# A loop over 16 heads written out as 60 steps in a row, on every engine of a linear-attention and mixture-of-experts kernel

## The chip, the cores and the metric

The kernel runs on one core of a Trainium2 chip. The metric is the device time of one execution in microseconds (us). The five engines of the core run instruction streams of their own and meet only at semaphores: TensorE (PE, with its weight loads shown as PEld), VectorE (DVE), ScalarE (ACT), GpSimd (POOL) and SyncE (SP, which issues DMAs here).

## The reference

The input is one sequence of 2048 tokens with 256 channels. Two blocks are added to it, each behind a layer norm:

- an attention block of the gated delta rule: 16 key heads of 128, 32 value heads of 128 (two for each key head), a causal convolution of four taps over q, k and v, and a state of 128 x 128 for each value head that is carried from token to token;
- a mixture of 8 experts, two for each token, with a capacity for each expert.

The core of the first block, which the change touches:

```python
q, k, v, z = jnp.split(qkvz, [KEY_DIM, 2 * KEY_DIM, 2 * KEY_DIM + VAL_DIM], axis=-1)
mixed = silu(causal_conv(concat([q, k, v]), conv_w))
q = _l2norm(q); k = _l2norm(k)          # q, k repeated for the two value heads

def step(state, ts):
    q_t, k_t, v_t, g_t, b_t = ts
    state = state * g_t[..., None, None]
    kv_mem = jnp.einsum('bhk,bhkv->bhv', k_t, state)
    delta = b_t[..., None] * (v_t - kv_mem)
    state = state + jnp.einsum('bhk,bhv->bhkv', k_t, delta)
    o_t = jnp.einsum('bhk,bhkv->bhv', q_t, state)
    return (state, o_t)
...
core = core * silu(z)
return jnp.einsum('bsv,hv->bsh', core, W_out)
```

## The kernel before

The program has three parts, each a block in which every engine has its own stream. The first (to L312) normalizes the input, transposes it and makes the gates of all heads. The second (`part2`, L318 to L1429) is the attention block. The third (`part3`, from L1432) adds the result to the input, routes the tokens and runs the experts.

In `part2` the tokens of a head are cut into 16 chunks of 128, and four chunks make a group of 512 tokens. An item `it = (h, k)` is group k of key head h; 16 heads with 4 groups make 64 items. Each item goes through four stages, and the stages of four successive items run side by side, which makes a software pipeline: one step works on the first stage of item i1, the second of i2 = i1 - 1, the third of i3 and the fourth of i4.

1. i1: projection to q, k and v (`pe_project`, L460), convolution and activation (`pool_taps`, `dve_conv`, `act_tanh`). For the first group of a head also the load of its weights by SP (L421) and their splitting in two parts by ACT (`act_wsplit`, L434) and DVE (`dve_wsplit`, L440).
2. i2: POOL prepares `g_m` (`pool_gm`, L587), from which PE makes the decays (`pe_decay`, L714) and ACT takes their exponential (L722); transposes of k, q and v; the triangular matrix and its inverse in ten stages of small matmuls (`pe_inv`, L853 to L893).
3. i3: the scan over the four chunks with the state (`pe_ks` L917 to `dve_state` L985), and the projection to z (`pe_z`).
4. i4: output transposes (L1029), gating and the output projection (`pe_out`, L1053).

The order of the work on each engine is written out by hand in `pe_step`, `act_step`, `dve_step`, `pool_step` and `sp_step`. In PE's order a step begins with L714 and ends with the last stage of the inverse, L893. ACT's step begins with the weight split at L434 (only where the item is the first of a head) and the exponential at L722, and ends with L840.

`steps` (L1372) calls the step function of an engine: four steps with constants that fill the pipeline, then a loop `Fori(0, NK - 1)` of 15 rounds with four steps in each, then three steps with constants that empty it. The loop runs on each engine by itself, with a counter in a register and a branch back at its end (L1380). The four steps of a round have i2 = (h, 3), (h+1, 0), (h+1, 1) and (h+1, 2).

Each semaphore counts up over the whole part, so the value to wait for is linear in the item's number (`count`, L54). Within the loop `h` is the register, and the wait needs an add ahead of it (in `wait`, L70). Where a first round could wait for zero, POOL and PE use `wait_apart` (L75 to L84), which adds a wait on a semaphore that was reached long before (`conv_loaded`, `zeroed`). Weights, gates and normalizations of a head are addressed with `bass.ds(head(it), 1)`, a slice whose place comes from the register.

Of the kernel before, what the change touches and what calls it, by code (L numbers as in the profile page):

```python
# [30 lines left out]
NK, RV = 16, 2  # L31
# [286 lines left out]
def part2(nc, scope, sem, sb, bank, env):  # L318
# [1053 lines left out]
    def steps(eng, step):  # L1372

        step(eng, (0, 0), None, None, None)
        step(eng, (0, 1), (0, 0), None, None)
        step(eng, (0, 2), (0, 1), (0, 0), None)
        if step is dve_step:
            dve.wait_ge(env["slots_zeroed"], 16 * env["NZERO"])
        step(eng, (0, 3), (0, 2), (0, 1), (0, 0))
        with eng.Fori(0, NK - 1) as h:  # L1380
            for k in range(NG, 2 * NG):
                step(eng, (h, k), (h, k - 1), (h, k - 2), (h, k - 3))
        h, k = NK - 1, NG - 1
        step(eng, None, (h, k), (h, k - 1), (h, k - 2))
        step(eng, None, None, (h, k), (h, k - 1))
        step(eng, None, None, None, (h, k))

    with nc.Block() as block:
        @block.sync
        def _(sp):  # L1390
            sp.dma_start(conv_all[:, :, :, :], conv_heads).then_inc(s["conv_loaded"], 16)
            steps(sp, sp_step)

        @block.tensor
        def _(pe):
            pe.wait_ge(s["zeroed"], 2)
            steps(pe, pe_step)

        @block.scalar
        def _(act):  # L1400
            steps(act, act_step)
# [447 lines left out]
```

## Time and profile before

| What | Value |
|---|---|
| Time, median of 3 runs (lowest to highest) | 3348.38 us (3336.51 to 3354.11) |
| The profiled execution, its own time | 3341.09 us |
| Span of its profile, first to last instruction | 3339.4 us |
| Mean granted TensorE clock in it | 0.942 |
| Instructions executed | 116149 |
| HBM traffic | 47.44 MB read, 16.78 MB written |

The span lies 1.7 us below the execution's own time. "Busy" of an engine is the time in which at least one of its work instructions ran; adds on registers, branches, semaphore waits and the issue of DMAs don't count. "Issue" is named where an engine was idle and no other engine's work or transfer explains it. A granted clock of 1.00 is TensorE's level of 2.4 GHz and 0.50 its level of 1.2 GHz; a value between is a mean over a stretch.

### The profile page before, as it was taken

What the parts mean: (1) busy time and instruction counts of PE and PEld (TensorE: products, weight loads), DVE (VectorE), ACT (ScalarE), POOL (GpSimd) and SP (SyncE); (2) the same over time, 40 slices, a digit from 0 to 9 for tenths busy, and PEclk for the clock granted to TensorE, in tenths of its full rate; (3) what the DMA queues carried; (4) which work ended last, traced back from release to release, by engine and by line L of the source; (5) the groups of instructions that cost most, each with busy time, mean ns of one, the idle gap of its engine ahead of it and who ended that gap; (6) DMA issues with size and microseconds to landing.
All of it is one profiled execution on the core that took longest, in us unless ns stands there. A gap on an engine that the chain in (4) does not pass through costs nothing. (4 is left out here: it accounts for less than half of the span.)

```text
span 3339.4 us, 116149 instructions
## 1 busy us (share of the span) xinstructions
PE 2861.2 (86%) x43962; PEld 2328.4 (70%) x43962; DVE 2330.8 (70%) x4885; ACT 1400.0 (42%) x4111; POOL 1884.9 (56%) x2484
## 2 busy tenths in 40 slices
PE   4699898989899998989899999899989898629993
PEld 2577777777777777777777777777777777417883
DVE  3788787878778787878787878788778787421112
ACT  2354444444444444444444444444444444201110
POOL 2766566666666666656565666666656565240003
PEclk9799999999999999999998999999999999759997
DMA  2000000000000000000000000000000000032222
GB/s 104 8 6 3 16 2 15 3 13 5 13 6 13 6 12 6 12 6 12 6 12 6 12 6 12 6 11 7 3 16 2 16 3 6 23 127 83 82 75 91
DMA packets 44209, 72.10 MB, mean 22 GB/s; under 512 B 3952, under 2 KB 32752, under 8 KB 42992
## 3 DMA queue, kind: packets, MB, share of 16 engines
q1 hardware_dynamic: 35312, 50.59, 4.8%
q8 instruction: 384, 6.29, 0.8%
q0 software_dynamic: 3072, 8.39, 0.8%
q10 hardware_dynamic: 5248, 5.24, 0.4%
q14 instruction: 193, 1.58, 0.2%
HBM read 47.44 MB, written 16.78 MB: 19 GB/s over the span
## 5 line engine op out<-in xcount | busy, mean ns | idle before, releaser
L950 ACT ACTIVATE u_sb<-bank,k_g 128x128 f32<-128x128 f32 x512 | 168.4, 367 | 357.2 <-PE bank L943 356.6
L490 ACT ACTIVATE raw<-bank 128x512 f32<-128x512 f32 x256 | 152.4, 595 | 368.4 <-PE bank L460 368.4
L629 POOL TENSOR_SCALAR k_p<-k_ss 128x4 f32<-128x4 f32 x64 | 12.9, 202 | 455.8 <-ACT junk L613 455.8
L664 POOL TENSOR_SCALAR k_d<-k_n,gate 128x128 f32<-128x128 f32 x512 | 262.9, 532 | 0.0
L935 DVE SCALAR_TENSOR_TENSOR resid<-bank,gate,v_n 128x128 f32<-128x128 f32 x512 | 161.2, 343 | 132.1 <-PE bank L917 108.1
L587 POOL TENSOR_TENSOR g_m<-upto,g_hl 128x1024 fp32r<-128x1024 f32 x128 | 250.0, 1974 | 2.2
L1053 PE MATMUL bank<-gated,wo_sb 128*128 128x512 f32 x512 | 247.0, 605 | 0.9 <-issue 0.9
L550 DVE SCALAR_TENSOR_TENSOR v_s<-raw,conv_w,v_s 128x512 f32<-128x512 f32 x256 | 242.9, 968 | 3.5 <-POOL v_s L542 1.2
L460 PE MATMUL bank<-x_hi,w_hi 128*128 128x512 f32 x512 | 225.5, 440 | 10.8 <-DVE w_lo L440 7.2
L985 DVE SCALAR_TENSOR_TENSOR state<-state,gate,bank 128x128 f32<-128x128 f32 x512 | 165.2, 333 | 84.9 <-PE bank L969 82.3
L768 DVE TENSOR_TENSOR blk_t<-a_t,m 32x256 f32<-32x256 f32 x256 | 220.9, 863 | 4.8
L540 POOL TENSOR_SCALAR tap<-raw,conv_w 128x512 f32<-128x512 f32 x256 | 216.3, 845 | 0.0
L969 PE MATMUL bank<-u_sb,k_d 128*128 128x128 f32 x1024 | 203.3, 300 | 5.6 <-issue 3.9
L1808 POOL DMA_INDIRECT y_g<-expert_rows,get_u x32 | 30.3, 947 | 310.8 <-DMA expert_rows<-y_sb 301.3
L460 PE MATMUL bank<-x_lo,w_hi 128*128 128x512 f32 x512 | 202.7, 396 | 0.0
L460 PE MATMUL bank<-x_hi,w_lo 128*128 128x512 f32 x512 | 202.2, 395 | 0.0
L917 PE MATMUL bank<-state,k_s 128*128 128x128 f32 x1024 | 199.3, 298 | 0.0
L969 PEld LDWEIGHTS bank<-u_sb,k_d 128*128 128x128 f32 x1024 | 159.6, 196 | 49.6 <-issue 38.7
L943 PE MATMUL bank<-resid,inv_t 128*128 128x128 f32 x1024 | 193.1, 302 | 0.4 <-DVE resid L935 0.4
L542 POOL TENSOR_TENSOR v_s<-v_s,tap 128x512 f32<-128x512 f32 x128 | 185.4, 1449 | 10.7
L960 ACT ACTIVATE o_q<-bank,q_e 128x128 f32<-128x128 f32 x512 | 160.6, 368 | 33.6 <-PE bank L926 19.3
L979 PE MATMUL bank<-u_sb,attn 128*128 128x128 f32 x1024 | 161.9, 282 | 4.9 <-issue 4.2
(263 smaller groups left out, 8309.1 us busy)
## 6 DMA issues: line engine op xcount, KB each, us to landing
w_sb<-w SPq DMA_DIRECT2D x16, 1024.0 KB, 9.0
w_sb<-w_heads SPq DMA_DIRECT2D x16, 512.0 KB, 4.2
slot_rows<-oacc SPq DMA_DIRECT2D x5, 1024.0 KB, 8.0
d_sb<-slot_rows SPq DMA_DIRECT2D x8, 640.0 KB, 10.5
expert_rows<-y_sb ACTq DMA_DIRECT2D x8, 640.0 KB, 8.6
w_sb<-w_heads SPq DMA_DIRECT2D x16, 256.0 KB, 3.1
wo_sb<-w_out SPq DMA_DIRECT2D x16, 256.0 KB, 2.6
x_all<-x SPq DMA_DIRECT2D x4, 512.0 KB, 5.1
```

The source lines that it names most:

```text
L460: last = pe.matmul(bank[0][:, :], w[:, t, cols], x[:, t, tokens], start=(n == 0), stop=(n == len(terms) - 1))
L540: pool.tensor_scalar(tap1[:, :], raw[:, j, 1:1 + GT], conv_w[:, j, 1:2], 1.0, ALU.mult, ALU.mult).then_inc(s["tap1_done"], 1)
L542: pool.tensor_tensor(conv_out(it, j), conv_out(it, j), tap1[:, :], ALU.add).then_inc(s["taps_done"], 1)
L550: dve.scalar_tensor_tensor(out=conv_out(it, j), in0=raw[:, j, k:k + GT], scalar=conv_w[:, j, k:k + 1], in1=conv_out(it, j), op0=ALU.mult, ...
L587: pool.tensor_tensor(g_m[:, n, :, :], upto[:, :].unsqueeze(1).to_broadcast([P, NU, T]), g_hl[:, n, g_of(it) * NU:(g_of(it) + 1) * NU].unsq ...
L664: last = pool.tensor_scalar(k_d[:, ring(it, 2), c, r, :], k_n[:, c, :], gate2[:, 0, g_of(it) * GC + c, r:r + 1], 1.0, ALU.mult, ALU.mult)
L768: last = dve.tensor_tensor(blk_t[rows, :, :], a_t[rows, :, rows], every(m16)[rows], ALU.mult)
L917: pe.matmul(scan_cols(r, 0), keys(it, c), state[:, r, :], start=True, stop=True).then_inc(s["ks_ready"], 1)
L943: pe.matmul(scan_cols(r, 1), inv_t[:, ring(it, 2), c * RV + r, :], resid[:, r, :], start=True, stop=True).then_inc(s["tr_ready"], 1)
L950: act.activation(u_sb[:, r, :], scan_cols(r, 1), ACT.Copy, scale=k_g[:, ring(it, 2), c, r:r + 1]).then_inc(s["u_ready"], 1)
L969: pe.matmul(scan_cols(r, 2), k_d[:, ring(it, 2), c, r, :], u_sb[:, r, :], start=True, stop=True).then_inc(s["ktu_ready"], 1)
L1053: last = pe.matmul(bank[2 + m][:, :], wo_sb[:, r, m * P:(m + 1) * P], gated[:, r, :], start=(r == 0), stop=(r == RV - 1))
```

## The change

`Fori` becomes a Python `for` over the same 15 heads. The builder then calls the step functions 60 times instead of four, with whole numbers for `h`, on all five engines.

```diff
@@ steps(eng, step), L1377
         if step is dve_step:
             dve.wait_ge(env["slots_zeroed"], 16 * env["NZERO"])
         step(eng, (0, 3), (0, 2), (0, 1), (0, 0))
-        with eng.Fori(0, NK - 1) as h:
+        for h in range(NK - 1):
             for k in range(NG, 2 * NG):
                 step(eng, (h, k), (h, k - 1), (h, k - 2), (h, k - 3))
         h, k = NK - 1, NG - 1
```

With a whole number for `h`, `count` returns a whole number, `wait` waits for a constant, `wait_apart` leaves out its add and its second wait (L78), and `bass.ds(head(it), 1)` has a fixed place.

What moves on PE at the loop's beginning, after the last matmuls of the fourth step (a row is a line of the kernel, its instruction, the tiles and the size; L1380 is the loop's own):

```order
 L893 MATMUL bank<-inv_t,pw 64x64 x8
-L1380 UNCONDITIONAL_BRANCH
-L1380 ISA
-L70 REGISTER_ALU
-L714 MATMUL bank<-g_m,after_r 128x512 x2
-L70 REGISTER_ALU
-L714 MATMUL bank<-g_m,after_r 128x512 x2
-L70 ISA
-L70 REGISTER_ALU
+L714 MATMUL bank<-g_m,after_r 128x512 x4
 L595 MATMUL bank<-ident,k_s 128x128 x4
```

The matmuls stay as they are and in their order; the register instructions between them and the branch into the loop are gone.

On PE at the end of a round, where the loop goes back to the rows above:

```order
 L893 MATMUL bank<-inv_t,pw 64x64 x8
-L1380 REGISTER_ALU
-L1380 COMPARE_AND_BRANCH
+L714 MATMUL bank<-g_m,after_r 128x512 x4
+L595 MATMUL bank<-ident,k_s 128x128 x4
+L1029 MATMUL bank<-ident,o_s 128x128 x4
```

The counter's add and the branch are gone; the first rows of the next step follow in the stream.

On ACT at the loop's beginning, where the weight split of the next head stands first in a round:

```order
 L840 ACTIVATE inv_t<-bank 64x8x64
-L1380 UNCONDITIONAL_BRANCH
-L1380 ISA
-L70 ISA
-L434 ACTIVATE w_hi<-w_sb 128x2x128
-L70 ISA
-L70 REGISTER_ALU
-L70 ISA
-L722 ACTIVATE decay<-bank 128x512
```

These rows stood once in the program and ran 15 times; the changed program has the split and the exponential once for each head and step, with nothing between them but their waits.

## Rows read from the trace of the kernel before

**Rows 1.** The page's busy times over the whole span.
```profile
PE 2861.2 (86%) x43962; PEld 2328.4 (70%) x43962; DVE 2330.8 (70%) x4885; ACT 1400.0 (42%) x4111; POOL 1884.9 (56%) x2484
```

**Rows 2.** Busy time in a stretch, with its columns: the whole loop.
```profile
core 0: us, PE busy (x) PEld busy (x) DVE busy (x) ACT busy (x) POOL busy (x), PEclk, DMA share, GB/s
...
224.70:2811.60 2586.90, 2343.64 (x39843) 1919.18 (x39841) 2066.77 (x4232) 1239.41 (x3690) 1661.59 (x2155) 0.97 0.03 9
```

**Rows 3.** Waits: who waited for what, us in total, times, longest.
```profile
ACT w_hi L434 <- issue: 42.1, 14, 3.7
...
PE bank L853 <- issue: 88.8, 88, 1.9
...
PE bank L714 <- issue: 49.5, 14, 4.4
```

**Rows 4.** Timeline of PE around one jump: start, length, instruction, idle before.
```profile
1424.19 1.14 PE L893 MATMUL bank<-inv_t,pw 64*64 64x64 f32 x16
1429.78 0.79 PE L714 MATMUL bank<-g_m,after_r 128*128 128x512 f32 x1 [4.45 <-issue]
```

**Rows 5.** Timeline of ACT around the same jump.
```profile
1429.40 0.42 ACT L434 ACTIVATE w_hi<-w_sb 128x256 fp32r<-128x256 f32 x1 [3.44 <-issue]
```

**Rows 6.** Timeline of PE where the loop is left.
```profile
2810.52 1.14 PE L893 MATMUL bank<-inv_t,pw 64*64 64x64 f32 x16
2811.59 1.19 PE L714 MATMUL bank<-g_m,after_r 128*128 128x512 f32 x4
```

**Rows 7.** Line L1380, the loop's branches: ns shortest/median/longest, first and last start.
```profile
L1380 PEldq COMPARE_BRANCH  x15: 83/3655/5047, 393.9 to 2810.7; - x15
...
L1380 DVEq COMPARE_BRANCH  x15: 55/63/74, 394.3 to 2811.4; - x15
...
L1380 ACTq COMPARE_BRANCH  x15: 40/45/50, 395.0 to 2811.8; - x15
```

**Rows 8.** DMA queues of instructions: packets, MB, share of 16 engines.
```profile
q8 instruction: 384, 6.29, 0.8%
...
q14 instruction: 193, 1.58, 0.2%
```

**Rows 9.** Stretches right after the jump of rows 4.
```profile
1429.80:1433.50 3.70, 3.70 (x13) 2.95 (x14) 0.42 (x1) 2.11 (x8) 0.00 (x0) 0.50 0.03 9
```

**Rows 10.** The 14 pairs of steps around a jump: the last and the sum.
```profile
2598.40:2687.80 89.40, 78.27 (x1329) 64.13 (x1328) 68.97 (x142) 41.72 (x124) 55.22 (x74) 0.96 0.05 15
sum 1249.90, PE 1112.13 PEld 912.96 DVE 968.13 ACT 584.92 POOL 775.23; mean PE 79.44 PEld 65.21 DVE 69.15 ACT 41.78 POOL 55.37
```

**Rows 11.** The 15 pairs of the other two steps of a round: the first and the sum.
```profile
265.20:350.70 85.50, 78.64 (x1329) 64.37 (x1329) 68.88 (x145) 40.69 (x122) 55.43 (x70) 0.96 0.01 3
...
sum 1255.60, PE 1155.80 PEld 944.23 DVE 1028.36 ACT 612.89 POOL 830.09; mean PE 77.05 PEld 62.95 DVE 68.56 ACT 40.86 POOL 55.34
```

**Rows 12.** Single steps: the fourth, the loop's first and last, one within it.
```profile
183.60:224.70 41.10, 39.15 (x666) 32.02 (x664) 33.29 (x69) 20.28 (x60) 27.00 (x36) 0.96 0.01 3
224.70:265.20 40.50, 37.97 (x667) 31.05 (x665) 36.02 (x72) 21.43 (x65) 29.86 (x38) 1.00 0.03 9
2770.70:2811.60 40.90, 37.74 (x667) 30.94 (x665) 34.27 (x71) 20.17 (x60) 26.40 (x31) 1.00 0.03 9
...
1517.80:1557.40 39.60, 37.82 (x667) 30.86 (x665) 35.68 (x73) 20.77 (x62) 28.40 (x35) 1.00 0.01 2
```

**Rows 13.** Waits of SP's queue.
```profile
SPq L1013 <- PE bank L1053: 1695.8, 15, 115.7
SPq L426 <- DVE w_lo L440: 895.6, 16, 86.6
```

**Rows 14.** Timeline of POOL around its jump of the same round.
```profile
1415.70 1.27 POOL L542 TENSOR_TENSOR v_s<-v_s,tap 128x512 f32<-128x512 f32 x1
1416.93 3.75 POOL L587 TENSOR_TENSOR g_m<-upto,g_hl 128x1024 fp32r<-128x1024 f32 x2
```

## Prediction

> **What bounds the kernel now.** I began with the page's busy times: TensorE (PE) works in 86% of the span, VectorE and ScalarE less [rows 1]. The loop over heads, whose 15 rounds of four steps are what the change rewrites, fills 2586.9 of the 3339.4 us [rows 2], so a step costs 43.1 us there. Everything outside it is untouched.
>
> Next I read the waits, for idle time that no engine's work explains ("issue"). PE stops 14 times, 49.5 us in all, before L714, the first matmuls of a step, and ScalarE (ACT) 14 times, 42.1 us, before L434, its first work in a loop round [rows 3]. Fourteen is the number of times that a loop of 15 rounds goes back. The timelines show one such place: PE's last L893 ends at 1425.3 us and L714 starts at 1429.78, after 4.45 us of issue idle [rows 4]; ACT has 3.44 us of it at the same place [rows 5]. When the loop is left instead, at 2811.6 us, the same two lines follow each other with no idle [rows 6]. The branch's own rows say what the engine did: PE's compare-and-branch takes 83 ns at its shortest, 3655 ns in the median and 5047 ns at most [rows 7]. ACT's branch row is short (45 ns), so its stop stands behind the branch. I take both to be the fetch of the loop's first instructions. That fits the instruction queues: 6.29 and 1.58 MB were fetched [rows 8] for 116149 executed instructions, 68 bytes each, so hardly any executed instruction was kept from round to round.
>
> A stop costs more than its idle time. In the 3.7 us after it PE runs at a granted clock of 0.50, the level of 1.2 GHz, where it had stood idle before [rows 9]. And ACT, behind its own stop, splits the weights late.
>
> So I compare steps. A pair of steps, one that ends in the jump back and one that starts behind it, takes 1249.9 / 14 = 89.3 us; the other two steps of a round take 1255.6 / 15 = 83.7 us [rows 10, 11]. The same kinds of step without a jump stand in the trace once each: the loop's very first step, 40.5 us, and its very last, 40.9 us, together 81.4 us, both at full clock [rows 12].
>
> **The change, part by part.**
>
> *The 14 jumps go.* From below: PE's idle time alone, 49.5 us [rows 3], if the half clock and the late ACT come back in another way. From above: 14 x (89.3 - 81.4) = 110 us, if every such pair becomes like the two single rows. Between them: 14 x (89.3 - 83.7) = 78 us, if the pair becomes like an average pair of the other two steps; those have half-clock stretches too (0.96 in the first such pair [rows 11]), and nothing excludes them here. I take **100 us**, nearer to the rows of the very same steps.
>
> *Register arithmetic goes.* Most waits of the loop have an add of their own on their engine, and POOL's have a second wait (on `conv_loaded`, long reached). Straight code of this kind runs already: the fourth step, written with constants, takes 41.1 us against 40.9 us for the loop's last step with registers [rows 12]. Taken plainly that is 0.2 us a step against the change, 60 x 0.2 = 12 us. But PE ran the straight one at 0.96 of its clock and was busy for 1.4 us longer (39.15 against 37.74 us); without that it is 1.2 us shorter, 60 x 1.2 = 72 us for the change. I take **zero**, nearest to the plain rows: a register add runs while PE's array still works on what was issued. If that cover is missing, the 12 us come back; the 72 us stay as an end.
>
> *Constants in head numbers* (`bass.ds(h, 1)` becomes a fixed slice, on SP's three DMAs per head and the copies of gates and convolution weights) go with this. SP's issues stand in waits for PE and VectorE, 1695.8 and 895.6 us in all [rows 13], so a shorter issue gains nothing. No instruction of work changes place on any engine.
>
> *More code.* The loop body becomes 60 steps in a row. For PE, VectorE and ACT no more is fetched than now, as the 68 bytes per instruction say. POOL differs: its jump costs nothing visible today (L542 ends at 1416.97 us, L587 starts at 1416.93 [rows 14]), so I take it to fetch nothing there, and it will have to. POOL is busy for 27.0 of 41.1 us in the straight step [rows 12], so I put this at zero: its 14 us of slack cover it.
>
> **Sum.** The profiled execution took 3341.1 us (span 3339.4). 3341 - 100 = **3241 us**. The median of the three runs is 3348.4, 0.2% over the profiled execution, so this is about 3% below either. What PE waits for next are its instructions inside a step: 88.8 us in 88 stops at L853, the small matmuls of the inverse [rows 3], which the change doesn't remove as such.
>
> **Rivals.**
>
> *B: the stops inside the steps go too* (faster still). A straight stream with fewer instructions could be fetched far enough ahead. For it: a step within the loop ran in 39.6 us, PE at full clock [rows 12]. Against it: the stops at L853 are there in code that is straight within a round. If 60 of 64 steps lose them, 88.8 x 60/64 = 83 us more: 3158 us. The Trainium skill, Runtime: NRT & Kernel Launch, "Instruction fetch mechanics", says that crossing a 16 KiB block of instructions is mostly hidden; by that rule the L853 stops would not be there, and the trace has them.
>
> *C: no change.* The stop is not the jump's: something else, late at the end of every fourth step, holds PE and ACT, and holds them in straight code as well. Then only the branch instruction goes. At PE's shortest branch row, 83 ns, that is 14 x 0.08 = 1 us: 3340 us. For it: ACT's and VectorE's branch rows are short (45 and 63 ns [rows 7]). Against it: no stop at the loop's exit [rows 6], and none ahead of the loop's first step, whose predecessor is the straight one of 41.1 us. The Trainium skill, Advanced Engine Details and Errata, "Control Flow Timing", gives a compare-and-branch about 108 ns; by it this rival would be the forecast. PE's rows up to 5047 ns speak against it.
>
> *D: slower.* POOL now has to fetch its stream, and stops like ACT does today, 42.1 / 14 = 3.0 us, once a step just ahead of `g_m` (L587), for which PE's L714 waits. If all of it is exposed in 60 steps: 180 us lost, 3341 - 100 + 180 = 3421 us. It outweighs the gain from 100 / 60 = 1.7 us of exposed stop per step. For it: POOL's loop shows no stop now [rows 14]. Against it: POOL's slack of 14 us a step, and the straight fourth step, where POOL ran fetched code and the step took 41.1 us.
>
> **How the numbers follow.** Forecast 0.75, B 0.12, C 0.07, D 0.06. Range: the forecast's own ends are 3341 - 49.5 = 3292 us (idle time alone), and 3241 - 72 = 3169, say 3170 us (straight step corrected for the clock). C, D and most of B lie outside, about 2 in 10. A measurement of this kernel can tell about 0.5% from no change, here 3332 to 3365 us around the median; forecast and B lie wholly below that: faster 0.87, same 0.07 (C), slower 0.06 (D).
>
> **What would show it.** In the changed kernel's waits "PE bank L714 <- issue" and "ACT w_hi L434 <- issue" should be gone or a few us, with no branch rows from the loop. The four kinds of step should be alike, 40 to 42 us, the pairs around a former jump no longer than the others, and the granted clock over the 60 steps above 0.97. L853's issue waits should stay within 60 to 110 us: near zero means B. A wait of PE's L714 for POOL's `g_m`, or issue waits on POOL, of over 1.7 us a step mean D. PE idle at the start of every fourth step with no branch means C, and the reading of the jump would be wrong.

## The result, and the profile after

| | Before | Changed kernel |
|---|---|---|
| Median of 4 runs each (lowest to highest), us | 3346.68 (3336.51 to 3354.11) | 3134.72 (3132.82 to 3134.93) |
| Ratio of the times, 95% interval | | 0.9367 (0.9342 to 0.9393) |
| The profiled execution: time, span, us | 3341.09, 3339.4 | 3134.93, 3133.2 |
| Mean granted TensorE clock | 0.942 | 0.961 |

The changed kernel is faster by 212 us, twice the 100 us of the forecast, and its time lies 35 us below the lower end of the range. The direction was right; one step of the sum failed.

The page's busy times and the two instruction queues, after (before: [rows 1, 8]):

```profile
span 3133.2 us, 107579 instructions
...
PE 2781.2 (89%) x43962; PEld 2255.5 (72%) x43962; DVE 2387.5 (76%) x4885; ACT 1398.5 (45%) x4111; POOL 1918.3 (61%) x2484
...
q8 instruction: 343, 5.62, 0.8%
...
q14 instruction: 132, 1.08, 0.1%
```

Busy time in the stretch of the 60 steps, with the columns of [rows 2]:

```profile
226.00:2607.20 2381.20, 2261.30 (x39843) 1844.07 (x39841) 2125.67 (x4233) 1238.20 (x3690) 1696.05 (x2155) 1.00 0.03 9
```

Against [rows 2] the stretch is 2586.90 - 2381.20 = 205.7 us shorter, so the gain is made there. It has two parts. PE's idle time fell from 2586.90 - 2343.64 = 243.3 to 2381.20 - 2261.30 = 119.9 us: 123 us. And PE's busy time fell by 2343.64 - 2261.30 = 82 us, with the same 39843 matmuls: the granted clock rose from 0.97 to 1.00, so the stretches at the level of 1.2 GHz are nearly gone. No idle time is seen in that second part, yet it is 40% of the gain.

PE's waits in the changed kernel (us in total, times, longest):

```profile
PE bank L853 <- DVE blk L773: 69.5, 64, 2.9
...
PE bank L853 <- issue: 24.8, 40, 1.5
PE bank L714 <- DVE oacc L1060: 13.7, 54, 0.7
PE bank L714 <- POOL g_m L587: 10.8, 1, 10.8
```

Against [rows 3], the stop of L714 for issue (49.5 us) is gone. In its place stand short waits for VectorE's sums (13.7 us in 54 times). The stop of ACT's L434 (42.1 us) is gone as well. What was not forecast is the second row: the stops at L853, the small matmuls of the inverse, fell from 88.8 us in 88 times to 24.8 in 40.

PE's timeline where the loop used to go back (start, length, engine, line; compare [rows 4]):

```profile
1495.80 0.92 PE L893 MATMUL bank<-inv_t,pw 64*64 64x64 f32 x13
1496.98 0.70 PE L714 MATMUL bank<-g_m,after_r 128*128 128x512 f32 x2 [0.27 <-DVE oacc L1060]
...
1497.83 0.70 PE L714 MATMUL bank<-g_m,after_r 128*128 128x512 f32 x2 [0.15 <-DVE oacc L1060]
```

And ACT's there (compare [rows 5]):

```profile
1496.80 0.58 ACT L840 ACTIVATE inv_t<-bank 64x512 f32<-64x512 f32 x1
1497.28 0.41 ACT L434 ACTIVATE w_hi<-w_sb 128x256 fp32r<-128x256 f32 x1
```

PE's 4.45 us of issue idle have become 0.27 us, with a named engine behind it, and ACT goes on without a gap.

The sums of the pairs of steps, over the same steps as in [rows 10, 11]: first the 14 pairs around a place where the jump was, then the 15 others.

```profile
sum 1111.20, PE 1056.38 PEld 862.45 DVE 996.58 ACT 582.43 POOL 791.39; mean PE 75.46 PEld 61.60 DVE 71.18 ACT 41.60 POOL 56.53
...
sum 1190.50, PE 1129.84 PEld 920.15 DVE 1058.90 ACT 614.19 POOL 848.53; mean PE 75.32 PEld 61.34 DVE 70.59 ACT 40.95 POOL 56.57
```

A pair takes 1111.20 / 14 = 79.4 and 1190.50 / 15 = 79.4 us. The former places of the jump can't be told from the others any more. But the others have become shorter too, from 83.7 us, where the change was expected to leave them as they were. This is the first sign of where the second 100 us come from.

A look inside the inverse shows it. One group of 64 small matmuls (64 rows of the trace; the program writes 32 matmuls, and each has two rows) before:

```profile
1458.68 0.43 PE L853 MATMUL bank<-t,a_t 32*32 32x32 f32 x26
1460.18 0.54 PE L853 MATMUL bank<-t,a_t 32*32 32x32 f32 x38 [1.07 <-issue]
```

The same group in the changed kernel:

```profile
1524.32 1.07 PE L853 MATMUL bank<-t,a_t 32*32 32x32 f32 x64
```

Before, PE ran 26 of the 64 and then stood for 1.07 us in the middle of the group, where the program has neither a wait nor a register instruction. After, the 64 run through.

Last, the control instructions themselves, on PE's queue and on the line of `wait` (operation, times, shortest / median / longest ns). Before:

```profile
L70 PEldq EVENT_SEMAPHORE  x1173: 51/51/1486, 81.8 to 2871.3; - x196
L70 PEldq ALU_OP  x1140: 32/32/36, 223.9 to 2801.9; - x190
L70 PEldq FUSED_REGOPS  x60: 37/37/48, 224.5 to 2649.9; - x60
...
L84 PEldq EVENT_SEMAPHORE  x600: 51/51/51, 242.9 to 2810.2; - x150
```

After:

```profile
L70 PEldq EVENT_SEMAPHORE  x1443: 51/51/1487, 81.2 to 2667.3; - x181
```

With the 600 adds of L82 and the waits of L79 (3 before, 63 after), PE executed 3576 control instructions of waits before and 1506 after: 2070 fewer, or 34.5 a step. By their rows they last 32 to 51 ns each in the median.

### The profile page after: what moved, and what is told of

It reads as the page before. It is cut to its first block and busy times, and to the rows that moved or that the text cites. A ratio compares the mean times of both kernels' runs of the same rounds, so it can differ in the third digit from the quotient of the medians.

```text
span 3133.2 us, 107579 instructions
## 1 busy us (share of the span) xinstructions
PE 2781.2 (89%) x43962; PEld 2255.5 (72%) x43962; DVE 2387.5 (76%) x4885; ACT 1398.5 (45%) x4111; POOL 1918.3 (61%) x2484
## 3 DMA queue, kind: packets, MB, share of 16 engines
q8 instruction: 343, 5.62, 0.8%
q14 instruction: 132, 1.08, 0.1%
## 5 line engine op out<-in xcount | busy, mean ns | idle before, releaser
L550 DVE SCALAR_TENSOR_TENSOR v_s<-raw,conv_w,v_s 128x512 f32<-128x512 f32 x256 | 318.1, 1262 | 2.4
L587 POOL TENSOR_TENSOR g_m<-upto,g_hl 128x1024 fp32r<-128x1024 f32 x128 | 266.7, 2104 | 2.5 <-POOL g_hl L581 0.4
L460 PE MATMUL bank<-x_hi,w_hi 128*128 128x512 f32 x512 | 226.4, 442 | 10.7 <-DVE w_lo L440 7.2
L969 PE MATMUL bank<-u_sb,k_d 128*128 128x128 f32 x1024 | 194.1, 292 | 1.1 <-ACT u_sb L950 1.0
L542 POOL TENSOR_TENSOR v_s<-v_s,tap 128x512 f32<-128x512 f32 x128 | 185.8, 1451 | 10.7
L943 PE MATMUL bank<-resid,inv_t 128*128 128x128 f32 x1024 | 185.4, 293 | 3.3 <-issue 1.6
L1756 DVE TENSOR_SCALAR h_t<-bank 128x320 f32<-128x320 f32 x64 | 31.4, 491 | 182.6 <-PE bank L1650 182.6
## 6 DMA issues: line engine op xcount, KB each, us to landing
d_sb<-slot_rows SPq DMA_DIRECT2D x8, 640.0 KB, 10.8
```

Source lines behind the costliest of these rows:

```text
L460: last = pe.matmul(bank[0][:, :], w[:, t, cols], x[:, t, tokens], start=(n == 0), stop=(n == len(terms) - 1))
L542: pool.tensor_tensor(conv_out(it, j), conv_out(it, j), tap1[:, :], ALU.add).then_inc(s["taps_done"], 1)
L550: dve.scalar_tensor_tensor(out=conv_out(it, j), in0=raw[:, j, k:k + GT], scalar=conv_w[:, j, k:k + 1], in1=conv_out(it, j), op0=ALU.mult, ...
L587: pool.tensor_tensor(g_m[:, n, :, :], upto[:, :].unsqueeze(1).to_broadcast([P, NU, T]), g_hl[:, n, g_of(it) * NU:(g_of(it) + 1) * NU].unsq ...
L943: pe.matmul(scan_cols(r, 1), inv_t[:, ring(it, 2), c * RV + r, :], resid[:, r, :], start=True, stop=True).then_inc(s["tr_ready"], 1)
L969: pe.matmul(scan_cols(r, 2), k_d[:, ring(it, 2), c, r, :], u_sb[:, r, :], start=True, stop=True).then_inc(s["ktu_ready"], 1)
```

## The experiments

Two theories were set against each other. **One: the jumps.** All of the gain comes from the loop's going back, on PE and ACT. **Two: jumps and control instructions.** The jumps give about what was forecast, and PE's register instructions and second waits cost the rest, where they stand ahead of small matmuls. Behind them were the questions which engine's loop matters and what sets the price of a control instruction. Each diff is against the changed kernel unless it says otherwise. "Before" is the kernel before in the same series of runs; the intervals are 95%.

### Registers kept, no jump back

```diff
-        for h in range(NK - 1):
-            for k in range(NG, 2 * NG):
+        with eng.Fori(0, 2, 2) as h:
+            for k in range(NG, (NK - 1) * NG):
                 step(eng, (h, k), (h, k - 1), (h, k - 2), (h, k - 3))
+        h = NK - 2
+        for k in range(NG, 2 * NG):
+            step(eng, (h, k), (h, k - 1), (h, k - 2), (h, k - 3))
```

The loop has one round of 56 steps, so all their waits and addresses still go through a register, and nothing goes back.

> 56 of the 60 steps stand in a row with no jump back, but keep the register arithmetic and the second waits on every engine. Two theories on the part of the gain that the forecast did not have (205 us in the loop against 100). Theory R (register instructions): they use up PE's instruction stream and cause the stops at L853 and the half clock behind them, about 94 us; the jumps cost about 111 us as their own pairs of steps showed. Then this kernel takes about 3134.7 + 94 x 56/60 = 3222 us, with L853 issue stops of about 80 us and steps of 41 to 42 us. Theory J (jumps): all 205 us come from the jumps, whose after-effects last through the whole round. Then it takes 3135 to 3150 us, with L853 issue stops near 25 us and steps of 39 to 40 us.

3245.21 us against 3338.13 before, ratio 0.9726 (0.9655 to 0.9797). So without the jumps 93 us are gained, and the register instructions hold back another 3245.21 - 3134.72 = 110 us, more than the 94 of Theory R. Its waits, and its 60 steps:

```profile
PE bank L853 <- issue: 75.6, 80, 1.9
```

```profile
225.10:2722.70 2497.60, 2310.62 (x39842) 1890.52 (x39841) 2070.96 (x4230) 1237.44 (x3691) 1673.77 (x2155) 0.98 0.03 9
...
580.50:589.60 9.10, 7.04 (x282) 6.21 (x276) 6.41 (x16) 3.42 (x12) 8.49 (x13) 1.00 0.02 4
589.60:597.00 7.40, 7.40 (x82) 6.47 (x81) 6.42 (x11) 2.80 (x8) 5.44 (x7) 0.54 0.01 2
```

In the loop's stretch the jumps are worth 2586.9 - 2497.6 = 89.3 us, and the registers 2497.6 - 2381.2 = 116.4 us. The stops at L853 are nearly all there. The last two rows, and the timeline of the same place, show what they drag behind them:

```profile
584.07 0.26 PE L853 MATMUL bank<-blk_t,blk 32*32 32x32 f32 x6 [0.50 <-issue]
...
584.58 0.61 PE L979 MATMUL bank<-u_sb,attn 128*128 128x128 f32 x4
...
588.63 0.37 PE L853 MATMUL bank<-blk,pt 32*32 32x32 f32 x19 [1.56 <-issue]
...
592.09 1.06 PE L979 MATMUL bank<-u_sb,attn 128*128 128x128 f32 x4
```

Two stops, of 0.50 and 1.56 us, come 4.6 us apart at full clock. From 589.6 us on PE is busy without a gap for 7.4 us, at 0.54 on average (the level of 1.2 GHz), and the same four matmuls of L979 take 1.06 instead of 0.61 us. Against the changed kernel the 116.4 us are 187.0 - 119.9 = 67 us more of idle time, 75.6 - 24.8 = 51 of it at L853, and 2310.6 - 2261.3 = 49 us more in which PE is busy with the same matmuls.

### Three rounds: two jumps

```diff
-        for h in range(NK - 1):
-            for k in range(NG, 2 * NG):
+        with eng.Fori(0, 3) as r:
+            h = r * 5
+            for k in range(NG, 6 * NG):
```

> A loop of three rounds with five heads each: two jumps back in place of 14, register arithmetic kept. Theory R: about 3222 + 2 x 8 = 3238 us, steps without a jump 41 to 42 us. Theory J: 205 / 14 = 14.7 us a jump, so 3135 + 29 = 3164 us, with steps of 39 to 40 us from one to two heads behind a jump on.

3266.55 us, ratio 0.979 (0.9708 to 0.9872): 28 us above the time of Theory R, 103 above that of Theory J. PE's L714 stops twice for 6.1 us in all, ACT's L434 twice for 4.8 us. That is (3266.55 - 3245.21) / 2 = 10.7 us a jump over the kernel with one round, against (3338.13 - 3245.21) / 14 = 6.6 us in the kernel before. The two runs lie 14 us apart, so the per-jump price by this route is loose. That the stops come with the jumps, two for two, is plain.

### PE alone, and all but PE

```diff
-        for h in range(NK - 1):
+        def four(h):
             for k in range(NG, 2 * NG):
                 step(eng, (h, k), (h, k - 1), (h, k - 2), (h, k - 3))
+        if step is pe_step:
+            for h in range(NK - 1):
+                four(h)
+        else:
+            with eng.Fori(0, NK - 1) as h:
+                four(h)
```

The second kernel has `is not` in place of `is`.

> Only PE's loop is written out; ACT, DVE, POOL and SP keep theirs. If PE's own stops are nearly all of the cost, both theories give about 3135 us plus what ACT's 14 stops of 3 us expose: 3135 to 3180 us. If ACT's and DVE's stops are as much the cause as PE's, it stays above 3240 us.

> PE keeps its loop; the other four are written out. If PE's own stream is the cause, nearly nothing is gained: 3310 to 3345 us, with 14 stops of PE before L714 (near 50 us) and L853 issue stops near 89 us. If the others matter as much, under 3240 us.

PE alone written out: 3203.17 us, ratio 0.96 (0.9528 to 0.9672). All engines but PE: 3334.15 us in 8 runs, ratio 0.9974 (0.9946 to 1.0002), which can't be told from no change. So the parts don't add: 135 us and about 4 us against 212 for both. The waits say why. With PE alone written out, ACT's row and then PE's:

```profile
ACT w_hi L434 <- issue: 31.2, 14, 2.5
```

```profile
PE bank L595 <- ACT decay L722: 37.8, 25, 2.9
```

With all but PE:

```profile
PE bank L853 <- issue: 81.5, 82, 1.9
...
PE bank L714 <- issue: 52.0, 14, 4.2
...
PE bank L595 <- ACT decay L722: 14.8, 48, 0.4
```

ACT's stop at the jump delays its exponential (L722), and PE waits for that one at L595: 37.8 us, with a longest wait of 2.9. In the second kernel that row is 14.8 us, its longest 0.4. As long as PE stops for 3 to 4 us at the same place, ACT's stop lies behind PE's and costs nothing.

### One engine left in its loop: ACT, DVE, POOL and SP

The same edit, with `step is not act_step`, `step is not dve_step`, and `step not in (pool_step, sp_step)`.

> The changed kernel with ACT's loop put back; all others written out. With PE written out and the four others in loops, the step that begins with a head's weight split took 43.9 us against 40.1 us, 14 x 3.8 = 53 us in all. If that is ACT's jump: 3180 to 3200 us, with ACT's L434 issue stop back (14 times, about 42 us). If it is VectorE's: near 3135 us.

> The changed kernel with VectorE's loop put back. With ACT's loop back it was 3179.5 us, 45 us over the changed kernel; with the loops of ACT, DVE, POOL and SP back 3203 us. If VectorE's jump is the other part of that: about 3135 + 20 = 3155 us. If it is hidden behind ACT's weight split, as VectorE's first work in a round waits for it: 3130 to 3142 us.

> The changed kernel with the loops of POOL and SP put back. Their jumps showed no stop, so written out or not they should be the same: 3130 to 3142 us. If POOL's second waits and register adds matter beside a faster PE: 3145 to 3160 us. If straight code cost POOL something, it is under 3125 us.

| Still in a loop | Time, us | Ratio to before (95%) | Over the changed kernel, us |
|---|---|---|---|
| ACT | 3179.53 | 0.9451 (0.939 to 0.9511) | 45 |
| DVE | 3139.23 | 0.9378 (0.9327 to 0.9429) | 5 |
| POOL and SP | 3140.61 | 0.9382 (0.9331 to 0.9433) | 6 |

The kernels of these differences ran on different chips, on which the kernel before took 3334 to 3360 us. The traces bear the differences out: the stretch of the 60 steps is 44 us (ACT), 3.5 us (DVE) and -0.9 us (POOL and SP) longer than the changed kernel's 2381.2.

ACT's jump is worth 45 us once PE's is gone: its stops at L434 are back with 29.7 us, and PE waits for its exponential at L595 for 37.2 us. Those of DVE, POOL and SP are within what a measurement can tell: VectorE does stop for 4.8 us in all at its own weight split (L440), which PE does not feel. With PE alone written out 68 us were missing (63.5 in the stretch), 23 more than ACT's 45; that rest isn't taken apart.

### PE's registers alone

PE as in "registers kept, no jump back", all other engines as in the changed kernel:

```diff
-        for h in range(NK - 1):
+        if step is pe_step:
+            with eng.Fori(0, 2, 2) as h:
+                for k in range(NG, (NK - 1) * NG):
+                    step(eng, (h, k), (h, k - 1), (h, k - 2), (h, k - 3))
+            rest = [NK - 2]
+        else:
+            rest = range(NK - 1)
+        for h in rest:
```

> Straight code without a jump on all engines; PE alone keeps register arithmetic and second waits (in 56 of 60 steps), the others have constants. If PE's register instructions are what cost the 110 us between the straight kernel with registers (3245 us) and the changed one (3135 us): 3235 to 3250 us. If those of the other engines matter: near 3135 us; half and half: 3190 us.

3250.14 us, ratio 0.966 (0.9581 to 0.974), with 78.3 us of issue stops at L853. That is 115 us over the changed kernel (102.4 in the stretch of the 60 steps, 2483.6 against 2381.2), and within 5 us of the kernel with registers on all engines (3245.21). So the second 100 us are PE's control instructions; no other engine's show in the time.

### The same number of instructions in three places

If a control instruction on PE has a price, adding some to the changed kernel must give it back. Three kernels add increments of a spare semaphore that nobody waits for; the work is unchanged.

```diff
+    spare_count = sem("spare_count")
+
+    def spare(pe, n):
+        for i in range(n):
+            pe.sem_inc(spare_count, 1)
```

First, `spare(pe, 36)` at the top of `pe_step`, ahead of L714. Second, `spare(pe, 6)` ahead of each of the first six stages in `pe_inv`. Third, one ahead of each matmul but the first in a projection, 30 a step:

```diff
         for n, (w, x, t) in enumerate(terms):
+            if n:
+                pe.sem_inc(spare_count, 1)
             last = pe.matmul(bank[0][:, :], w[:, t, cols], x[:, t, tokens], ...
```

> The changed kernel, with 36 spare semaphore increments in PE's stream at the start of each step, ahead of L714: about as many instructions as the register arithmetic added (2251 over 60 steps, 37 or 38 a step), all far ahead of the small matmuls of the inverse. Theory S (place: the sequencer's time among the small matmuls is what counts): they cost their own time at the step's start at most, 36 x 0.05 = 1.8 us a step if nothing covers it (3243 us) and nothing if covered (3135 us), and L853's issue stops stay near 25 us. Theory L (length: more instructions to fetch per step): L853's issue stops go back to 75 to 90 us, near 3245 us.

> The same 36 increments a step, six ahead of each of the first six stages of the inverse. Theory S: L853's issue stops grow to 80 us or more, 3220 to 3300 us. Theory L: the same as with the increments at the step's start, within 15 us.

> The changed kernel with 30 spare semaphore increments in PE's stream a step, one between any two of the six matmuls of each projection (L460, 512 columns, one begins every 0.23 us). At a step's start 36 increments cost 4.5 us (0.126 us each), all of it exposed and no further stop at L853; six ahead of each stage of the inverse cost 1.5 us a step and the stops at L853. If what counts is whether PE's array has work for the sequencer's time, these are covered (0.126 against 0.23 us): 3130 to 3155 us, with L853's issue stops near 25 us. If spare instructions cost their time anywhere: 60 x 30 x 0.126 = 227 us more, 3362 us. If they bring the L853 stops back by their number alone: 3210 to 3250 us.

| Increments a step, and place | Time, us | Ratio to before (95%) | Over the changed kernel, us |
|---|---|---|---|
| 36, in one piece at the step's start | 3515.51 | 1.0449 (1.0379 to 1.0519) | 381 |
| 36, six ahead of each of six stages of the inverse | 3229.78 | 0.96 (0.9535 to 0.9664) | 95 |
| 30, between the matmuls of the projections | 3130.04 | 0.9396 (0.9326 to 0.9466) | -5 |

Waits, timeline and busy time of the first:

```profile
PE bank L714 <- issue: 284.7, 63, 4.7
...
PE bank L853 <- issue: 22.3, 41, 1.3
```

```profile
1515.40 1.14 PE L893 MATMUL bank<-inv_t,pw 64*64 64x64 f32 x16
1521.02 2.04 PE L714 MATMUL bank<-g_m,after_r 128*128 128x512 f32 x4 [4.48 <-issue]
```

```profile
244.60:2976.80 2732.20, 2369.11 (x39840) 1943.17 (x39840) 2125.56 (x4229) 1245.41 (x3689) 1699.86 (x2155) 0.94 0.03 8
```

Behind the last matmuls of the step PE's array has nothing left, and most of the increments' time lies open: 284.7 / 63 / 36 = 0.126 us each. On PE's queue the 36 begin 0.15 us apart, about three times what their rows of 51 ns say, so neither theory had this time. The stops themselves are 60 x 4.5 = 271 us of the 351 that the stretch is longer. PE's idle time grew by only 2732.2 - 2369.1 - 119.9 = 243 us, since the stops cover other waits, such as the 13.7 us of L714 for VectorE's sums. The rest is the half clock again: PE is busy for 2369.1 - 2261.3 = 108 us longer, at 0.94.

The second, then the third, whose line numbers are 4 higher (its L857 is L853):

```profile
PE bank L853 <- issue: 78.1, 118, 1.9
```

```profile
PE bank L857 <- issue: 19.9, 36, 1.5
```

Ahead of the small matmuls 36 increments bring the stops at L853 back to 78.1 us and cost 95 us (96.4 in the stretch), nearly what the registers had cost. They do so in two ways: 66 of the 118 stops, 28.8 us, stand ahead of a group's first matmul, where the increments themselves lie open; 52, 49.3 us, stand in mid-group like the 40 of the changed kernel (24.8 us). Among the projections' 128x512 matmuls, of which one begins every 0.23 us, 30 cost nothing (the stretch is 6 us shorter, 2375.0). Both kernels execute about as many instructions (109883 and 109499) and fetch as much on PE's queue (5.77 and 5.75 MB). So neither the count of the instructions nor the volume fetched makes the 100 us between them; where they stand does. The third kernel also has its increments one at a time and not six in a row, and no run separates that from the place.

### A hint for the loop's branch

Against the kernel before:

```diff
-        with eng.Fori(0, NK - 1) as h:
+        with nc.Fori(0, NK - 1, engines=[eng.engine], hint_back_edge=True) as h:
```

```profile
L1380 PEldq COMPARE_BRANCH  x15: 87/3018/3528, 390.0 to 2775.4; - x15
```

```profile
PE bank L853 <- issue: 91.4, 86, 1.9
...
PE bank L714 <- issue: 24.6, 10, 3.0
```

The hint takes ACT's stop from 42.1 to 0.2 us and PE's from 49.5 to 24.6; PE's branch still takes 3018 ns in the median (3655 without, [rows 7]). It gets back 39 us, less than half of what the jumps cost, a time between the two that were expected, and leaves the registers.

No kernel beat the changed one by more than a measurement can tell. Those with DVE, or POOL and SP, in their loops are within 0.2% of it, with a shorter program.

## Why the prediction missed

**"The 14 jumps go": right, and well sized.** Forecast 100 us between 49.5 and 110; measured 93 us by the times of the kernel with one round, 89.3 us in its loop's stretch. That the stop's idle time is only a part, and that the half clock behind it counts, held: the 89.3 us are 243.3 - 187.0 = 56 us of PE's idle time and 2343.6 - 2310.6 = 33 us in which it is busy for longer. The late ACT, which the prediction counted too, cost nothing that can be told while PE stopped at the same place (all but PE written out: ratio 0.9974). Rival C falls: in straight code the matmuls of L714 have no stop for issue at all. The Trainium skill, Advanced Engine Details and Errata, "Control Flow Timing", gives a compare-and-branch about 108 ns; PE's 3655 ns in the median and 93 us for 14 of them decide against it for a loop as long as this. The Trainium skill, Runtime: NRT & Kernel Launch, "Instruction fetch mechanics", says that a taken branch to instructions that are not at hand waits for their fetch, and the stops at the jumps agree with that: before each of PE's 14 a packet of 16384 bytes on its instruction queue (q8) ended 1.8 to 2.4 us before L714 went on.

**"Register arithmetic goes": this step failed.** It was put at zero, with ends of 12 us lost and 72 us gained, for the reason that "a register add runs while PE's array still works on what was issued". Measured: 110 us (all engines) and 115 us (PE's alone), or 116 and 102 in the stretch of the 60 steps. It named second waits for POOL only, where PE ran 600 of them (L84). The cover was argued for the array as a whole and not for the place. Where 512-column matmuls stand, it is there for increments, as those among the projections show. Ahead of the small matmuls of the inverse it is not. The ends came from one step in each form [rows 12], and the upper one was set aside for the plain rows. But its correction for the clock was right: it puts the straight step at 41.1 - 1.4 = 39.7 us, and 2381.2 / 60 = 39.7 us is what the steps of the changed kernel take on average. The half clock of that one step lies in its first 4 us, at 0.59, behind a wait of 1.87 us for ACT in the step before; it was no cost of straight code. The step with registers, 40.9 us, was shorter than such steps are without a jump, 2497.6 / 60 = 41.6 us on average. So the corrected rows gave 72 us of the 116, and the plain ones nothing.

**The L853 stops.** The forecast held them to be what PE waits for next, not removed "as such", within 60 to 110 us. They fell to 24.8. This is Rival B, in a part: 64 of its 83 us of idle time, and the half clock behind them besides, which B had not priced. A straight stream alone was not enough for it: the kernel with one round is straight and keeps 75.6 us. B's time of 3158 us was the nearest of all, and was given 0.12. The argument against B, that the stops stand in code that is straight within a round, was sound as to the jump; it overlooked that this straight code was full of register instructions.

**The other steps.** Constants in head numbers: nothing, as forecast (SP and POOL in their loops make no difference). More code: nothing, and less is fetched than before (5.62 and 1.08 MB against 6.29 and 1.58). Rival D does not happen: L714's wait for `g_m` is 10.8 us, once in the whole run. The steps are alike, as expected, but at 39.7 us each (2381.2 / 60) and not 40 to 42.

**What PE lacks at these stops** is its next instructions. They fall inside a group of 64 matmuls, where no control instruction stands, and the DMA packets in the traces show a fetch ahead of every one: all 88 stops of L853 for issue before, and all 40 in the changed kernel, end 1.2 to 1.7 us after a packet of 16384 bytes on q8 has ended. Around the stop of 1.07 us shown above, where PE goes on at 1460.18 us, that packet runs from 1457.88 to 1458.84 us (the last column is GB/s):

```profile
1456.70:1457.70 1.00, 1.00 (x68) 0.88 (x67) 0.87 (x2) 0.95 (x4) 0.75 (x1) 1.00 0.00 0
1457.70:1458.90 1.20, 1.20 (x51) 1.04 (x40) 0.94 (x3) 1.20 (x4) 1.20 (x2) 1.00 0.05 14
1458.90:1460.20 1.30, 0.23 (x27) 0.12 (x13) 0.56 (x2) 0.59 (x3) 1.30 (x1) 1.00 0.00 0
```

In the loop before, 115 of 357 such packets were followed by a stop on PE at that distance; in the kernel with one round it was 100 of 324, in the changed kernel 45 of 317. Between the last two the number of fetches hardly differs; how many of them PE's array covers does. Rival B's remark that the stops would not be there if crossings were mostly hidden goes too far: even before, two in three were hidden.

**What stays open** is why control instructions ahead of small matmuls leave more fetches uncovered. It may be that the time spent on them leaves the array less work in hand when the next block is due. Where a stop follows, the array runs dry 1.6 us after the packet's start in the median of the kernel with one round and 2.05 us after it in the changed kernel, which fits; no run tests it alone. The 24.8 us that remain in the changed kernel are of the same kind, and nothing tried here removed them.

## What to carry to other kernels

Price a register add or a second wait by where it stands in its engine's stream: free behind matmuls that keep the array busy for longer than the instruction takes (seen here with increments), and dear ahead of runs of tiny ones or at a point where the array has run out. Judge a loop engine by engine beside the bound engine, and expect parts that don't add: here ACT's jump cost nothing as long as PE stopped at the same place, and 45 us afterwards. And when a profile shows a bound engine at a lower clock behind its own stops, count that as part of the stop's price: here it was 82 of 206 us.

## What the runs showed of the hardware that was not expected

- On PE a semaphore increment whose row lasts 51 ns begins 0.15 us after the one before it, and 0.126 us of that is lost where nothing covers it (284.7 us for 63 x 36). The row is not the price.
- PE's stops at L853 come in mid-group (in the kernel before, 11 to 54 rows into 64), away from the instructions that bring them about, and each, there and in the changed kernel, ends 1.2 to 1.7 us after a 16384-byte packet on PE's instruction queue.
- Two stops of 0.50 and 1.56 us, 4.6 us apart, were followed by 7.4 us at 0.54 of the clock, in which PE was never idle. Between the kernel with one round and the changed one PE's busy time for the same matmuls differs by 49 us, at a granted clock of 0.98 against 1.00.
- The branch hint removed ACT's stop almost wholly (42.1 to 0.2 us) and PE's by half.
